# Attention kernel on eight cores: other order for the stores of the split queries and keys, and for the decoder's first norm

**Trace summary.** One profiled execution on the slowest core, in us unless ns is written; L12 is line 12 of the kernel. 1 busy time (PEld: TensorE's weight loads), 2 busy tenths in 40 slices (PEclk: granted clock), 3 DMA queues, 4 the chain that ended last, 5 costly groups with the idle time before them and its releaser, 6 DMA issues. The chain is left out here.

```text
span 592.2 us, 20176 instructions; the slowest of 8 cores (581.9 to 592.2 us)
## 1 busy us (share of the span) xinstructions
PE 565.1 (95%) x8406; PEld 372.4 (63%) x8406; DVE 483.4 (82%) x1466; ACT 384.8 (65%) x560; POOL 43.1 (7%) x133
## 2 busy tenths in 40 slices
PE   6989999999999999899999999999999899889996
PEld 2548666666666666576666666665555444578865
DVE  2849999999999999799999999999850433699643
ACT  4542877777777777577777777777777065488522
POOL 3300000000000000000000000000000500000000
PEclk9999999999999999899999999999999899999996
DMA  6767354243253341533314224202000242221000
GB/s 147 173 168 159 66 185 109 59 126 99 65 145 93 110 119 42 151 89 105 99 47 139 77 66 112 79 20 67 3 6 1 49 122 63 85 75 61 2 1 5
DMA packets 37768, 50.19 MB, mean 85 GB/s; under 512 B 13780, under 2 KB 31260, under 8 KB 37436
## 3 DMA queue, kind: packets, MB, share of 16 engines
q1 hardware_dynamic: 36590, 48.25, 30.3%
q10 hardware_dynamic: 1088, 0.65, 0.5%
HBM read 41.57 MB, written 6.07 MB: 80 GB/s over the span
## 5 line engine op out<-in xcount | busy, mean ns | idle before, releaser
L854 DVE CUSTOM_DVE_ANT_0 p_bank<-p_bank,strip 121x484 f32<-121x484 f32 (+2 forms) x576 | 362.5, 691 | 10.2 <-PE p_bank L484 4.2
L725 ACT ACTIVATE work<-p_bank 121x968 f32<-121x968 f32 x192 | 187.7, 977 | 103.2 <-PE p_bank L518 84.8
L507 PE MATMUL p_bank<-queries,keys 111*32 111x484 bf16 (+5 forms) x2304 | 176.9, 368 | 3.6 <-issue 2.4
L535 PE MATMUL p_bank<-work,values 121*32 121x361 f32 (+1 forms) x1536 | 160.0, 468 | 0.8 <-ACT work L727 0.8
L484 PE MATMUL p_bank<-keys,queries 72*32 72x484 bf16 (+4 forms) x2100 | 147.5, 367 | 0.0
L484 PEld LDWEIGHTS p_bank<-keys,queries 72*32 72x32 bf16 (+2 forms) x2100 | 82.7, 97 | 58.0 <-issue 6.9
L727 ACT ACTIVATE work<-p_bank 121x476 f32<-121x476 f32 x192 | 107.8, 562 | 0.0
L507 PEld LDWEIGHTS p_bank<-queries,keys 111*32 111x32 bf16 (+2 forms) x2304 | 75.3, 95 | 43.9 <-ACT work L725 16.7
L854 DVE DVE_READ_ACCUMULATOR2_ANT tops<- 121x1 f32 (+1 forms) x576 | 82.3, 143 | 0.0
L518 PE MATMUL p_bank<-band,turn_in 108*32 108x284 bf16 (+17 forms) x1088 | 77.2, 246 | 0.0
L535 PEld LDWEIGHTS p_bank<-work,values 121*32 121x32 f32 (+1 forms) x1536 | 56.2, 111 | 12.7 <-issue 3.1
(11 more groups left out here) (256 smaller groups left out, 466.1 us busy)
## 6 DMA issues: line engine op xcount, KB each, us to landing
strip<-in_line SPq DMA_DIRECT2D x70, 218.8 KB
queries<-d_qp SPq DMA_DIRECT2D x15, 203.1 KB
keys<-d_kp SPq DMA_DIRECT2D x15, 203.1 KB
strip<-in_line SPq DMA_DIRECT2D x14, 217.4 KB
strip<-in_line SPq DMA_DIRECT2D x2, 1311.6 KB
t_cbias<-in_cross_line SPq DMA_DIRECT2D x4, 564.1 KB
d_step<-step_rows SPq DMA_DIRECT2D x12, 135.4 KB
keys<-d_step SPq DMA_DIRECT2D x16, 101.5 KB
```

Of the source, the lines that this page charges most:

```text
L507: far = nc.tensor.matmul(b_ps[SUB * i:SUB * i + height, c, 0:CW[c]], m.keys[j][0:ROWS, KT * t + SUB * i:KT * t + SUB * i + height], m.quer ...
L535: last = nc.tensor.matmul(o_ps[32 * q:32 * q + 32, 0:QC], m.values[j][0:rows, t, :], probs[0:rows, t % 2, QC * q:QC * q + QC], start=(t == ...
L725: nc.scalar.activation(out[:, 0:CH * LOW].rearrange("p (c x) -> p c x", c=LOW), b_ps[0:rows, 0:LOW, 0:CH], ACT.Exp).then_inc(low_exp, 1)
L854: nc.vector.tensor_tensor_reduce(out=block_ps, in0=block_ps, in1=m.strip[i][0:rows, x0:x0 + w], scale=1.0, scalar=-3e38, op0=ALU.add, op1= ...
```

**Old kernel.**

- measured time, median of three runs: 594.57 us
- profiled execution, its time: 594.68 us
- its slowest core's span (core 5): 592.2 us
- spans of the eight cores: 581.9 to 592.2 us
- PE, DVE, ACT, POOL busy: 95%, 82%, 65%, 7% of the span
- bytes moved by DMA: 50.19 MB, mean 85 GB/s

**Computes.**

```python
def _ln(x, s, b):
    m = jnp.mean(x, axis=-1, keepdims=True)
    v = jnp.mean((x - m) ** 2, axis=-1, keepdims=True)
    return (x - m) * jax.lax.rsqrt(v + EPS) * s + b

def _mha(xq, xkv, w_in, b_in, w_out, b_out, bias):
    q = (xq @ wq.T + bq).reshape(Bq, Tq, H, hd).transpose(0, 2, 1, 3)
    k = (xkv @ wk.T + bk).reshape(Bq, Tk, H, hd).transpose(0, 2, 1, 3)
    v = (xkv @ wv.T + bv).reshape(Bq, Tk, H, hd).transpose(0, 2, 1, 3)
    scores = jnp.einsum('bhqd,bhkd->bhqk', q, k) / jnp.sqrt(hd)
    scores = scores + bias[None]
    attn = jax.nn.softmax(scores, axis=-1)
    out = jnp.einsum('bhqk,bhkd->bhqd', attn, v)
    return out.transpose(0, 2, 1, 3).reshape(Bq, Tq, D) @ w_out.T + b_out

x = src + _mha(_ln(src, n1_s, n1_b), ..., eb)     # encoder: 1444 x 1444 scores, 16 heads
yn = _ln(y, dec_n1_s, dec_n1_b)                   # decoder: 100 tokens
y = y + _mha(yn, yn, ..., sb)
```

**Patch.** SyncE no longer stores the pieces of all 16 heads in six transfers while head 0's copies are under way. It waits until head 0's 12 copies have landed, stores the pieces of heads 1 to 3 in six transfers, then the values, then loads head 1's operands and stores the first group of step rows; the pieces of heads 4 to 15 are stored, in six more transfers, behind head 0's last loads. The load of head 4 and later ones waits for those. Head 0's pieces are no longer stored. The decoder's first norm has its variance matmul ahead of block 4 of the first pass and its two VectorE instructions ahead of block 12 of head 0; the unread matmuls in front of the first pass are 17 in a row instead of 16 and 5.

```diff
--- before.py
+++ after.py
@@ -58,6 +58,7 @@
 HIGH_PARTS, LOW_PARTS = 4, 2
 LOW_AT = 4 * NC
 TURN_AT = 3
+VAR_AT, NORM_AT = 4, 12
 FILL = 112
 A_EACH = NA // NT
 A_AHEAD = 5
@@ -223,7 +224,7 @@
              "q_mm", "k_mm", "v_mm", "q_out", "k_out", "v_out", "masked", "gathered", "scored", "biased", "topped", "expd", "inverted",
              "turned_mm", "turned_out", "averaged", "scaled", "biased_o"))
         x_in = [sem(f"x_in{c}") for c in range(NC)]
-        qk_st, first_in, last_den_in, last_att_in, den_inverted = (sem(n) for n in ("qk_st", "first_in", "last_den_in", "last_att_in", "den_inverted"))
+        qk_st, qk_late_st, first_in, last_den_in, last_att_in, den_inverted = (sem(n) for n in ("qk_st", "qk_late_st", "first_in", "last_den_in", "last_att_in", "den_inverted"))
         n1 = Norm(nc, ctx, m, "n1", "d_n1s", "d_n1b")
         tops = [sb(f"tops{i}", [KT, NT, NC], fp32) for i in range(2)]
         shift, level, shift_rest = (sb(n, [KT, NT], fp32) for n in ("shift", "level", "shift_rest"))
@@ -282,19 +283,22 @@
                 sp.wait_ge(k_ready, NC)
                 for r in range(3):
                     sp.dma_start(*first_keys(s, r)).then_inc(first_in, 16)
-            for s in range(3):
-                if s == 2:
-                    sp.wait_ge(q3, NC)
-                    sp.wait_ge(k3, NC)
-                sp.dma_start(m.d_qp[:, s, :, :], qp[s][:, :, :].rearrange("p c x -> p (c x)")[:, 0:T]).then_inc(qk_st, 16)
-                sp.dma_start(m.d_kp[:, :, s, :], kp[s][:, :, :].rearrange("p c x -> p (c x)")[:, 0:T]).then_inc(qk_st, 16)
+            def store_pieces(a, z, stored_all):
+
+                for s in range(3):
+                    sp.dma_start(m.d_qp[a:z, s, :, :], qp[s][HD * a:HD * z, :, :].rearrange("p c x -> p (c x)")[:, 0:T]).then_inc(stored_all, 16)
+                    sp.dma_start(m.d_kp[a:z, :, s, :], kp[s][HD * a:HD * z, :, :].rearrange("p c x -> p (c x)")[:, 0:T]).then_inc(stored_all, 16)
+
+            sp.wait_ge(first_in, 16 * 12)
+            store_pieces(1, SLOTS, qk_st)
             sp.wait_ge(v_out, NC)
             sp.dma_start(m.d_v.rearrange("h p x -> p h x"), v[:, :, :, :].rearrange("p h t d -> p h (t d)")).then_inc(v_st, 16)
-            step_group_stores(sp, m, 0)
             sp.wait_ge(qk_st, 96)
             load_scored(sp, m, 1)
+            step_group_stores(sp, m, 0)
             sp.wait_ge(v_st, 16)
             load_near(sp, m, 0)
+            store_pieces(SLOTS, H, qk_late_st)
             step_group_stores(sp, m, 1)
 
             def store(u):
@@ -332,6 +336,7 @@
                 if 1 <= u and u + SLOTS - 1 < H:
 
                     sp.wait_ge(multiplied, u * NT)
+                    sp.wait_ge(qk_late_st, 96)
                     load_scored(sp, m, u + SLOTS - 1)
                     load_near(sp, m, u + SLOTS - 1)
                 if u:
@@ -408,10 +413,7 @@
             pe.wait_ge(v_out, 1)
             n1.tensor_centre(pe, m.y, scentred_ps)
             pe.wait_ge(q_out, 1)
-            for _ in range(16):
-                nc.tensor.matmul(bank[:, 0, 0:CH], m.centre[:, :], x[:, 0:CH], start=True, stop=True)
-            n1.tensor_var(pe, svar_ps)
-            for _ in range(5):
+            for _ in range(17):
                 nc.tensor.matmul(bank[:, 0, 0:CH], m.centre[:, :], x[:, 0:CH], start=True, stop=True)
 
             def decoder():
@@ -558,6 +560,8 @@
             pe.wait_ge(v_out, NC)
             attention_steps, decoder_steps = last_attention(), decoder()
             for n in range(WIDE):
+                if n == VAR_AT:
+                    n1.tensor_var(pe, svar_ps)
                 if n in LAST_ATTENTION:
                     next(attention_steps)
                 first_pass(*divmod(n, NA))
@@ -823,7 +827,6 @@
                 then(nc.vector.tensor_copy(m.delta_pieces[32 * s:32 * s + 32, :], dpiece[s][32 * s:32 * s + 32, :]), 6 + s)
             dve.wait_ge(ind_in, 16)
             step_group(nc, m, 0)
-            n1.vector_normed(dve, scentred_ps)
             nc.vector.memset(pieces[:, :, :], 0.0).then_inc(dve_zeroed, 1)
             for i in range(2):
 
@@ -846,6 +849,8 @@
                         dve.wait_ge(m.strip_in[i], strip_landed(u))
                     if n == LOW_AT and u >= 2:
                         dve.wait_ge(m.strip_low[i], 16 * LOW_PARTS * (u // 2))
+                    if n == NORM_AT and u == 0:
+                        n1.vector_normed(dve, scentred_ps)
                     if n == TURN_AT and u:
                         turn_pieces(u - 1)
                     x0 = CH * c - KT * t + STRIP0
```

**Estimate beforehand.** Bound by when block 0 of the first pass can start, then by gapless VectorE. 2.3 us gained at that start less 0.5 us for the norm gave a net gain of about 1.8 us: 592.8 us, range 589.8 to 595.8.

**Outcome.** The edit cost 0.76% of the run time.

The changed kernel takes 598.54 us (median of six runs, 597.55 to 600.07) against 593.45 us (six runs) for the kernel before: ratio 1.0076, 95% interval 1.0043 to 1.0109. It is slower by 5 us; 592.8 us had been forecast.

A forecast was written before the change was run, and what follows sets the result against it.

The forecast's parts named there:

- Block 0 starts sooner: Start of the first pass, slowest core: block 0 waits for the copies alone, starting at about 38.8 instead of 41.1, 2.3 us gained.
- Norm in VectorE's busy stretch costs 0.5 us: First pass: the norm's two VectorE instructions move from its idle 2.97 us into the busy stream, 0.5 us put back.
- Six more issues of about 0.8 us nearly fill that gap, so little should be lost: SyncE's stores: chain starts some 3 us later; over 6 us between last step stores (57.8) and head 0's shift (66.2) absorbs it.
- The slower way: Late stores (1.6 MB) queue ahead of head 0's shift, delaying the second pass by 4 us: about 597 us; slower, chance 0.04.
- a fall of the clock in TensorE's idle time ahead of block 0: TensorE's 3 to 4 us of idle time: a clock drop would cost under 1 us, since blocks are bound by VectorE.
- VectorE as the limit: From block 0's start VectorE works without a gap, block after block, so a shift of that start carries to the end.
- the pause of 2.29 us for the norm's square: Ahead of block 0 on the slowest core: TensorE idle 2.29 us after 16 unread matmuls; the change removes this wait.

**Why the prediction was wrong.**

The prediction was 592.8 us (589.8 to 595.8), a gain of 1.8 us; measured were 598.54 us, a loss of 5.1 us against 593.45 (ratio 1.0076, 1.0043 to 1.0109).

**The main cause of the loss** is where the change puts the 1.6 MB of pieces of heads 4 to 15 (96 rows of 2,888 bytes, six times). In the kernel before, the stores of the pieces were issued from 32 to 43 us, most of that time beside matmuls that nobody reads. The change stores these heads' pieces from 57 us on (issue of 5.8 us), ahead of two things that the second pass needs: the store of the second group of step rows and head 0's shift. With these stores taken out altogether the kernel took 0.9978 times the time of before (0.9950 to 1.0007) instead of 1.0076, and head 0's result was copied at 94.0 us instead of 102.6 (95.9 before); that is the gain of about 1.8 us that was forecast, seen in the trace, while the interval of the time still takes in no gain. With the same stores put behind the shift, the waits for shift and step rows went, a wait of 3.9 to 6.2 us for head 2's keys came in their place, and the kernel was no faster (1.0149, 1.0083 to 1.0216). With the stores' part of the change alone, the norm left as it was, head 0 was copied at 102.1 us.

**Block 0 starts sooner: right, the size roughly.** 2.3 us were forecast for the slowest core, to 38.8 us; the median over the cores went from 39.6 to 37.6 us. The copies land sooner without the big stores among them (with the stores still there and only the norm moved, block 0 started at 39.5 us), and the wait for the norm's square is gone.

**Norm in VectorE's busy stretch costs 0.5 us: right.** At full clock TensorE took 31.2 us from block 0 to the end of the 51 blocks that run ahead of the second pass, before 30.7. (Before, the norm's two VectorE instructions had stood just ahead of VectorE's last idle stretch and not in it, as the prediction had read; it changes nothing here.)

**"Six more issues of about 0.8 us nearly fill that gap, so little should be lost": this step failed.** The gap is that between the issue of the second group of step rows and that of head 0's shift, 6.4 us on the core that was read. The step's own figures already overfill it: 3 us of later start and 4.8 us of issues are 7.8 us. Measured, the six issues took 5.8 us but began only 0.6 us behind the point where the kernel before had issued those step rows (medians 57.0 and 56.4). What the step put at nothing is a wait and a time of data:

- *The wait for the step rows.* The late stores stand ahead of the step rows' stores too, which were issued at 62.7 us instead of 56.4. ScalarE reuses two buffers for the step rows: for the last group it waits until the second group's store has landed. It landed some 4 us behind the end of its issue in both kernels (3.9 and 4.0 us on the two cores of before that waited for it, median 4.0 after). So ScalarE waited 5.1 to 9.5 us, then worked 5.7 us, and only then took the first exponent, at 76.2 us instead of 71.0. This was the later of the two gates: with the last group left out, the first exponent came 3.2 us sooner (73.0 us). An estimate from these rows says how much of it is place in the program alone: 57.0 us, 5.8 for the late stores' issue, 2.3 for the step rows' as before, 4.0 to landing and 5.7 of work make 74.8 us, 3.8 of the 5.2 us.
- *The time of the data.* Behind the late stores the issues are stretched. From 56 to 66 us the DMA share on core 7 was 0.70, where it had been 0.36. The stores of the step rows took 3.7 us to issue instead of 2.3 and those of the shift 3.5 instead of 1.6 (medians; 4.29 for 1.69 on core 7), although the shift had been ready since 63.5 us. Its load was issued at 71.5 us, before at 67.4, and TensorE waited 1.3 to 5.9 us for it. With issues of the old length the load would have been issued at about 67.8 us (57.0, 5.8, 2.3, 1.6 and 1.1 to landing), by this estimate 0.4 us later than before: for this gate the data was nearly all of the loss.

The Trainium skill, "DMA: Bandwidth & Descriptors", section "Queues, rings and completion order", has each DMA engine take the descriptors of one ring in ring order. The trace is compatible with that, and does not prove it: the shift's stores were held up in their issue, and once issued on core 7 they landed within 1.1 us, as before (1.0). The runs do not separate order in the queue from plain contention.

**The slower way had been named, but too small and too unlikely.** The prediction gave "late stores delay the second pass by 4 us, about 597 us" and put a chance of 0.04 on slower by over 1% and 0.90 on within 1%. The shift's load did come 4.1 us later, but the first exponent came 5.2 us later. Missing in that price were the wait for the step rows, told above, and the clock:

- The prediction put a fall of the clock in TensorE's idle time ahead of block 0 at "under 1 us", and none in the later wait. Between 75 and 80 us the clock stood at 0.50 to 0.59 on seven of eight cores, the 1.2 GHz level for most of the stretch, and from the first exponent to head 0's copy it took 26.7 us; with matmuls kept running in the wait it took 24.8, as before. That is 1.9 us. The forecast took VectorE as the limit, but in the second pass TensorE was busy throughout before the change (25.0 of 25 us from 75 to 100 us on seven of eight cores). On one core TensorE had waited 4.1 us ahead of block 0; its clock was at 0.50 from 39 to 49 us, and the 51 blocks took 35.1 us instead of 31.2. The Trainium skill, "TensorE: Matmul & The Clock Gate", Part 1, says that the clock is throttled by default and that activity releases it; the traces agree, with 0.50 behind an idle stretch and 1.00 again later.

**The norm's part was taken as harmless apart from 0.5 us. It is not.** Put alone into the kernel before, it made the kernel slower: 596.78 us, ratio 1.0054 (1.0024 to 1.0085). There TensorE ran out of its 17 unread matmuls 3.3 to 4.5 us before the copies landed, and the clock fell on all eight cores. In the kernel before, the pause of 2.29 us for the norm's square, which the prediction counted as waste, and the five matmuls behind it had kept TensorE's idle time ahead of block 0 short, and the clock stayed at 1.00. In the changed kernel the copies land sooner, and this cost is paid in full on one core only, the one with the 4.1 us wait, and in part on two more.

The sum up to head 0's copy, medians over the cores: 2.0 us gained at block 0, 0.8 lost to the norm and to the low clock there on some cores (so 1.2 us ahead at the end of the 51 blocks, 69.1 for 70.3 us), 6.4 lost to shift and step rows (the first exponent is then 5.2 us late), and 1.9 to the clock behind them; that makes 7.1 us late, where 6.7 were measured (medians do not add up exactly). The time of the slowest core grew by 5.1 us, 1.6 less than that. From head 0's copy to their end the cores needed 486.4 to 494.8 us in the two profiled executions, and the clock goes with that spread: on five cores of the kernel before and two of the changed one it fell once more between 460 and 480 us (0.89 to 0.94 over 450 to 480 us), and these needed 489.6 to 494.8 us, the other nine 486.4 to 490.0. So the early loss is partly hidden by later falls that happened to be fewer; why they were fewer is not shown. The cost of the low clock in the early wait also shows only in the trace: the kernel with matmuls in the wait took 600.23 us, no less than the changed one.

**What to carry to other kernels.**

When a transfer is moved, look first at what stands behind it in the same issuing program and who waits for that to land, then price both its issue and its data. Here six issues of 1.6 MB in all moved the store of the step rows by 6.3 us, and the data stretched the issue of the 8.5 kB of shift; in both places tried behind 56 us these stores held up something that an engine was about to need. Beside matmuls that nobody reads, at 32 to 43 us, they only held up head 0's copies by some 2 us. A buffer that is stored and reused ties an engine to the store's landing, so list these waits before a store is delayed. Unread matmuls ahead of a stage are part of its time: count how long TensorE idles after they end, as the stage's first microseconds may run at half the clock.

**What the runs showed of the hardware.**

TensorE's granted clock fell after waits of a few microseconds, but not after every one. With only the norm moved, waits ahead of block 0 of 3.3 to 4.5 us lowered it on all eight cores (0.50 to 0.68 from 40 to 45 us). Waits of 1.1 to 3.0 us lowered it on some cores and not on others: in the kernel with the late stores behind the shift, a wait of 1.56 us on core 5 gave 0.74 from 36 to 40 us and 0.87 from 40 to 45, one of 1.78 us on core 2 gave 0.89 and 0.75, and one of 1.50 us on core 3 left it at 1.00. A short idle time is thus a risk and not a fixed price, and cores that run one program differ by 4 us in the stage behind it. And the issue of a small DMA is stretched by large ones ahead of it: four stores of about 2 kB took 4.29 us to issue behind the late stores, and 1.69 us without them.
